# Order of the work around two feed-forward groups: statistics moved one step ahead, an earlier transposition, no filler products, changes of group, layer and ending reordered

## What was changed

The statistics of the first group move from the last step to the end of the step before it (after `queries_lo`, ahead of that step's `normalise`), and `group_power` moves ahead of the last weight split on GpSimd. In the last step the filler products (`pe.matmul` of V with itself) are dropped, `group_transpose` stands between the two `transpose_p`, `spread_sums` ahead of both `weigh_v`, `sums_out` between the two copies of probabilities and `spread` behind `group_hi`. In the change of groups, `group_scaled` and `group_low` stand ahead of `low` of chunk 4, and the two products of the rotary tables move to chunk 5 and to the next group's chunk 1. In the change of layers, the table of Exp is loaded behind `queries_hi` and the queries are rotated one chunk earlier. In the ending, `end_normalise` of the first group moves from chunk 3 to chunk 5.

```diff
@@ -1418,9 +1418,6 @@
                 last.then_inc(a_S, 1)
 
             def transpose_p(i, g):
-                if i == TILES - 1:
-                    for _ in range(2):
-                        pe.matmul(psum[0:DH, 1, 0:2 * P], V[:, 0, 0:DH], V[:, 0, 0:2 * P], start=True, stop=True, skip_group_check=True)
                 pe.wait_ge(a_exp, 2 * qn(l, i) + g + 1)
                 for j in range(2):
                     for a2 in range(2):
@@ -1473,11 +1470,11 @@
                 if l == 0 and first:
                     project_out(pe, TILES - 1)
                 transpose_p(i, 0)
+                if last:
+                    group_transpose(pe, l * FG)
                 transpose_p(i, 1)
                 if last:
-                    for _ in range(2):
-                        pe.matmul(psum[0:DH, 1, 0:2 * P], V[:, 0, 0:DH], V[:, 0, 0:2 * P], start=True, stop=True, skip_group_check=True)
-                    group_transpose(pe, l * FG)
+                    spread_sums(pe, l, i)
                 else:
                     transpose_k(pe, l, i + 1)
                 weigh_v(i, 0)
@@ -1485,7 +1482,8 @@
                     transpose_q(pe, l, i + 1)
                 if i + 2 < TILES and not late_x:
                     transpose_h(pe, l, i + 2, keys_out=i + 1)
-                spread_sums(pe, l, i)
+                if not last:
+                    spread_sums(pe, l, i)
                 weigh_v(i, 1)
                 if late_x:
                     transpose_h(pe, l, i + 2, keys_out=i + 1)
@@ -1573,11 +1571,13 @@
                 if not last:
                     squares(act, l, i + 1, 0)
                 probs(i, 0)
+                if last:
+                    sums_out(i)
                 probs(i, 1)
                 if not last:
                     values(act, l, i + 1)
                     keys_hi(act, l, i + 1)
-                sums_out(i)
+                    sums_out(i)
                 if not last:
                     queries_hi(act, l, i + 1)
                 if l == 0 and Q0 < i < Q0 + 3:
@@ -1587,7 +1587,8 @@
                 else:
                     if i + 2 < TILES:
                         shifted_hi(act, l, i + 2)
-                    spread(i)
+                    if not last:
+                        spread(i)
                 if l == LAYERS - 1:
                     if first:
                         act.activation(shifts[:, KV0:TILES], shifts[:, KV0:TILES], ACT.Copy, scale=-1.0).then_inc(m_norm, 1)
@@ -1599,9 +1600,11 @@
                 values(act, l, Q0)
                 keys_hi(act, l, Q0)
                 queries_hi(act, l, Q0)
+                act.activation(table_fence[:], mhalf8[:, 0:1], ACT.Exp)
             for i in range(Q0, TILES):
                 step(i)
             group_hi(act, l * FG, 0)
+            spread(TILES - 1)
 
             act.activation(table_fence[:], mhalf8[:, 0:1], ACT.Gelu)
             outputs(TILES - 1)
@@ -1675,8 +1678,10 @@
                         rotate(ve, l, i + 1, 1)
                     maxima(i, 1)
                 if last:
-                    group_statistics(ve, l * FG, 0)
                     group_normalise(ve, l * FG, 0)
+                    attention_residual(ve, l, i - 1)
+                    probs(i, 0)
+                    sums(i)
                 else:
                     norms(ve, l, i + 1, 1)
                     if l == 0 and first:
@@ -1684,23 +1689,26 @@
                     rotate(ve, l, i + 1, 0)
                 if late_x:
                     tail_sum(ve, i - Q0 + 2)
-                if not first:
+                if last:
+                    group_scaled(ve, l * FG)
+                    probs(i, 1)
+                elif not first:
                     attention_residual(ve, l, i - 1)
                 elif l == 0:
                     residual(ve, TILES - 1)
                 if late_x:
                     tail_x1_statistics(ve, i - Q0 + 2)
-                probs(i, 0)
                 if not last:
+                    probs(i, 0)
                     norms(ve, l, i + 1, 0)
-                sums(i)
-                probs(i, 1)
-                if not last:
+                    sums(i)
+                    probs(i, 1)
                     keys_lo(ve, l, i + 1)
                     queries_lo(ve, l, i + 1)
                 else:
-                    group_scaled(ve, l * FG)
                     group_low(ve, l * FG, 0)
+                if i == TILES - 2:
+                    group_statistics(ve, l * FG, 0)
                 if i + 2 < TILES and not late_x:
                     shifted_lo(ve, l, i + 2)
                 normalise(i)
@@ -1776,11 +1784,12 @@
                 if l == 0 and Q0 + 1 < i < Q0 + 4:
                     tail_norm(gp, i - Q0 + 1)
                 scale_q(gp, l, i)
+                if i == TILES - 1:
+                    group_power(gp, l * FG)
                 if i > Q0 + 1:
                     ffn_weights_lo(i - Q0 - 2)
                 if l == 0 and i < Q0 + 3:
                     tail_r_norm(gp, i - Q0 + 2)
-            group_power(gp, l * FG)
 
 
 
@@ -1955,9 +1964,6 @@
                             first_hi(act, l + 1)
                         if c == 4:
                             squares(act, l + 1, Q0, 1)
-                        if c == FC - 1:
-
-                            act.activation(table_fence[:], mhalf8[:, 0:1], ACT.Exp)
                     if b == 0 and c < 3 and l + 1 < LAYERS:
                         attention_weights_hi(act, l + 1, c)
 
@@ -1996,6 +2002,9 @@
                     if c == 0 and b:
                         residual(b - 1)
                     gated(G, b, c)
+                    if not last and c == 4:
+                        group_scaled(ve, G + 1)
+                        group_low(ve, G + 1, b + 1)
                     low(G, b, c)
                     if not last:
                         if c == 1:
@@ -2004,29 +2013,26 @@
                             group_statistics(ve, G + 1, b + 1)
                         if c == 3:
                             group_normalise(ve, G + 1, b + 1)
-                        if c == 4:
-                            group_scaled(ve, G + 1)
-                            group_low(ve, G + 1, b + 1)
-                        if l + 1 < LAYERS and c in (3, 5):
-                            tables(ve, l + 1, c // 4)
                         if l + 1 < LAYERS and c in (1, 5):
                             attention_weights_lo(ve, l + 1, c // 4)
+                        if l + 1 < LAYERS and c == 5:
+                            tables(ve, l + 1, 0)
                     elif l + 1 < LAYERS:
                         if c == 0:
                             attention_weights_lo(ve, l + 1, KD)
                         if c == 1:
                             first_lo(ve, l + 1)
+                            tables(ve, l + 1, 1)
                             ve.wait_ge(a_tabs, 2 * (l + 2))
                         if c == 3:
                             rotate(ve, l + 1, Q0, 1)
                         if c == 4:
                             norms(ve, l + 1, Q0, 1)
-                        if c == 5:
                             rotate(ve, l + 1, Q0, 0)
                     else:
                         if c == 1:
                             end_statistics(ve, 0)
-                        if c == 3:
+                        if c == 5:
                             end_normalise(ve, 0)
             residual(FG - 1)
 
```

## The program it belongs to

```python
def _layer(x, wqkv, qs, ksc, wo, lg, lb, w1, b1, w2, b2):
    h = shift_token(x)                     # second half of the features comes from the token before
    q, k, v = jnp.split(h @ wqkv, 3, axis=-1)
    ...                                    # 8 heads of 64, l2norm, scales, rotary_xpos
    o = local_attention(q, k, v)           # windows of 128 tokens: own and previous window
    x = x + o @ wo
    h = shift_token(x)
    mu = h.mean(-1, keepdims=True)
    var = h.var(-1, keepdims=True)
    h = (h - mu) / jnp.sqrt(var + 1e-05) * lg + lb
    h = h @ w1 + b1
    a, g = jnp.split(h, 2, axis=-1)
    h = a * jax.nn.gelu(g, approximate=False)
    return x + h @ w2 + b2

for l in range(2):
    x = _layer(x, ...)
x = x0 + _layernorm(x)
```

## Where the time went without the edit

| what | before |
|---|---|
| median of 3 runs | 378.31 us |
| profiled execution, its own time | 378.13 us |
| span of its slowest core (core 2) | 376.3 us |
| spans of the eight cores | 374.6 to 376.3 us |
| PE (TensorE) busy | 333.1 us, 89% |
| DVE (VectorE) busy | 281.3 us, 75% |
| ACT (ScalarE) busy | 226.9 us, 60% |
| POOL (GpSimd) busy | 169.9 us, 45% |
| granted clock, 196.2 to 212.95 us (last step, layer 0) | 0.90 |
| granted clock, 212.95 to 252.5 us (feed-forward, layer 0) | 1.00 |
| granted clock, 315.0 to 332.05 us (last step, layer 1) | 0.90 |
| granted clock, 365.0 to 376.3 us (ending) | 0.62 |

### Its profile

How to read it: one execution, slowest core, us unless ns; L and a number is a source line. 1 busy time by engine, 2 the same in 40 slices (tenths; PEclk the granted TensorE clock), 3 DMA queues, 4 the chain that set the end, 5 groups by cost and what they waited for, 6 DMA issues and landing times.

```text
span 376.3 us, 6648 instructions; the slowest of 8 cores (374.6 to 376.3 us)
## 1 busy us (share of the span) xinstructions
PE 333.1 (89%) x2372; PEld 272.7 (72%) x2372; DVE 281.3 (75%) x815; ACT 226.9 (60%) x505; POOL 169.9 (45%) x159
## 2 busy tenths in 40 slices
PE   7797878899899999999997898997999997989981
PEld 4485756678777867877875797985787786679871
DVE  3664877998976977889878467866797797646673
ACT  0584766778462257788875573255888886463330
POOL 1303544644563967297782030143747867002120
PEclk9987899999999999999998999998999999899995
DMA  7900005000600000000005300060000000000001
GB/s 158 354 11 0 1 19 206 0 3 0 237 0 3 1 2 0 2 2 1 2 24 177 132 14 2 6 229 2 0 3 3 1 2 23 1 2 14 2 13 57
DMA packets 4902, 16.02 MB, mean 43 GB/s; under 512 B 646, under 2 KB 2054, under 8 KB 4358
## 3 DMA queue, kind: packets, MB, share of 16 engines
q1 hardware_dynamic: 4870, 15.60, 12.3%
HBM read 14.29 MB, written 0.66 MB: 40 GB/s over the span
## 4 chain that ended last, share of the span: by engine, by line
PE 41%; DVE 31%; ACT 10%; issue 8%; POOL 7%; DMA 2%; POOLq 0%; SPq 0%; DVEq 0%; ACTq 0%
PE psum L399 7%; PE psum L401 6%; PE psum L400 6%; DVE Pm L1634 5%; DVE cacc L938 5%; PE psum L1447 4%; POOL rnk L1737 3%; PE psum L1416 2%; PE psum L583 2%; POOL rk L1741 2%; DMA stage<-w_in 2%; PE psum L1429 2%; DVE gg L1972 2%; ACT ggT_hi L1943 2%; PE psum L1423 2%
## 5 line engine op out<-in xcount | busy, mean ns | idle before, releaser
L1525 ACT ACTIVATE Pm<-Pm,nb,s8q 128x256 f32<-128x256 f32 x80 | 47.1, 591 | 13.8 <-DVE nb L1639 13.7
L399 PE MATMUL psum<-hnT_hi,w_hi 128*128 128x384 f32 (+3 forms) x88 | 28.4, 322 | 5.2 <-DVE hnT_lo L1854 5.2
L1943 ACT ACTIVATE ggT_hi<-gg 128x384 fp32r<-128x384 f32 (+3 forms) x24 | 11.3, 471 | 30.5 <-DVE gg L1972 30.5
L938 DVE SCALAR_TENSOR_TENSOR cacc<-convx,msm,cacc 128x256 f32<-128x256 f32 x36 | 26.2, 730 | 4.0 <-ACT cacc L685 3.1
L1634 DVE CUSTOM_DVE_ANT_0 Pm<-psum,mask_sets 128x256 f32<-128x256 f32 x80 | 29.1, 419 | 0.0
L399 PE MATMUL psum<-wqkv_hi,hT_hi 128*128 128x512 f32 x64 | 27.6, 432 | 1.0 <-DVE hT_lo L1318 0.9
L1725 POOL TENSOR_TENSOR t<-t 128x512 f32<-128x512 f32 x10 | 13.0, 1296 | 33.5 <-DVE t L1354 33.5
L400 PE MATMUL psum<-hnT_lo,w_hi 128*128 128x384 f32 (+3 forms) x88 | 27.2, 309 | 0.0
L401 PE MATMUL psum<-hnT_hi,w_lo 128*128 128x384 f32 (+3 forms) x88 | 27.1, 308 | 0.0
L401 PE MATMUL psum<-wqkv_hi,hT_lo 128*128 128x512 f32 x64 | 25.7, 401 | 0.0
L400 PE MATMUL psum<-wqkv_lo,hT_hi 128*128 128x512 f32 x64 | 25.7, 401 | 0.0
(11 more groups left out here) (252 smaller groups left out, 1134.1 us busy)
## 6 DMA issues: line engine op xcount, KB each, us to landing
stage<-wqkv SPq DMA_DIRECT2D x2, 1536.0 KB, 8.3
stage<-w SPq DMA_DIRECT2D x2, 1386.0 KB, 8.3
tab<-rot SPq DMA_DIRECT2D x2, 768.0 KB, 10.7
stage<-w SPq DMA_DIRECT2D x2, 768.0 KB, 9.8
stage<-w_in SPq DMA_DIRECT2D x2, 612.0 KB, 7.7
xin<-x_in SPq DMA_DIRECT2D x4, 256.0 KB, 9.0
stage<-wo SPq DMA_DIRECT2D x2, 512.0 KB, 9.2
stage<-w_out SPq DMA_DIRECT2D x1, 512.0 KB, 9.0
```

The costliest lines, as they stand in the source:

```text
L399: pe.matmul(dst, hi_w, hi_x, start=start, stop=False, skip_group_check=True)
L938: ve.scalar_tensor_tensor(acc, convx[:, c, k:k + MW], convw[:, k, c:c + 1], acc, ALU.mult, ALU.add).then_inc(m_conv, 1)
L1525: last = act.activation(Pm[:, at, :, :], Pm[:, at, :, :], ACT.Exp, bias=nb[:, head:head + 1], scale=s8q[:, head:head + 1], accum_out=rs[:, ...
L1943: act.activation(ggT_hi[0:w, c, 0:tokens(b)], gg[c % 2][0:w, 0:tokens(b)], ACT.Copy).then_inc(f_gghi, 1)
```

## Expected

Feed-forward chunks were taken as bound by TensorE, so gains carry through: 2.7 + 2.4 + 2.0 + 0.4 + 1.5 = 9.0 us, 378.3 − 9.0 = 369.3 us. Predicted 369.5 us, range 366.5 to 374.0.

## Timing with the edit

New time over old: 0.9912, so faster.

The changed kernel took 375.61 us (median of 5 runs, 373.91 to 376.57), the kernel before 378.67 us (5 runs, 377.74 to 379.58): a ratio of 0.9912, 95% interval 0.9886 to 0.9938, so the time fell by 0.9%, beyond the noise but by less than 2%. The forecast was 369.5 us (366.5 to 374.0). The profiled execution after took 375.61 us, and its slowest core (core 0) spans 373.8 us. In the whole document a run in which the cores of one die ran at a lower clock throughout is left out.

A forecast was written before the change was run, and what follows sets the result against it.

The forecast's parts named there:

- the last steps: Last attention step of each layer: earlier statistics, power and transposes, no fillers, start the up-projection sooner; 2.7 and 2.4 us gained.
- the layer change: From layer 0 to layer 1: earlier rotation removes the `rq` wait, Exp table loads while ScalarE waits; 0.4 us gained.
- the ending: End of layer 1: most of TensorE's 2.3 us wait for `ggT_lo` returns, some lost to GpSimd's addition; 1.5 us gained.
- the forecast's strongest way to slower: Output projection to first up-projection: without fillers TensorE's lower clock costs some 4 us more per layer, about 382 us; slower 0.05.
- The group change: Change of feed-forward groups, both layers: scaling before `low` and later table products take most of the `hnT_lo` waits; 2.0 us.

## Review

### Why the forecast had the direction and missed the size

The change made the kernel faster, by 3.1 us where 8.8 us were forecast. **Main cause:** GpSimd's last weight split now starts 3.4 us later (199.13 us instead of 195.76 on the same core), because the power in front of it waits for the statistics, and it holds up VectorE's small `nb` product (the scaled maxima that the exponentials need) for 2.2 us in both layers. With the split cut to one column per chunk the kernel took 370.55 us instead of 375.61: 5.1 us, the largest loss that a run shows. It is not 5.1 us of the 6.1 us that were missed, as other terms gave more than forecast: by stretches of the timeline, the last steps gave 2.6 us less than forecast, and the layer change with the step after it 2.8 us less.

**The last steps** (forecast 2.7 and 2.4 us, measured 1.6 and 0.9 us). The forecast had the moved statistics delay tile 6's normalisation, and with it the exponentials, by 1.4 us, and it had no term for GpSimd's power moving ahead of the split. This missing term is the step that failed. The normalisation did come 1.44 us later. But measured from the queries' lo part `nb` was ready after 6.10 us instead of 3.09. With the split cut short it was ready after 3.95 us, so the statistics alone make it 0.86 us later than before, less than the 1.4 us forecast, and the hold-up adds 2.15 us. The output projection is held by the same instruction, as its input `oT_lo` stands next on VectorE. Together the other terms gave more than forecast: with the split cut short the last steps took 12.46 and 12.97 us, 4.2 and 4.1 us less than before. The hint stood in the trace before: there too the split ended at 199.22 us and `nb` at 199.25 us, after 0.34 us instead of 0.16. The forecast knew of the effect, as it charged it to the ending, but did not look for it where the change moved a GpSimd instruction.

The Trainium skill (SBUF — State Buffer, "SBUF: two separate sides") describes it: VectorE and GpSimd share one pair of ports, which is "an exclusive lock, not a bandwidth split" for the instruction that starts first. This case agrees: `nb`, with two inputs in SBUF, ended 0.02 us after the split, while `bn_stats` and the normalisation of `o`, with one SBUF input each, ran beside a split in their usual 0.67 and 0.69 us.

**The clock** (the forecast's strongest way to slower: without fillers TensorE stays at the lower clock). It did fall further, from 0.90 granted to 0.78 in the last step, but not for want of fillers: with four of the six back in each last step the kernel took 379.1 us, at a granted 0.80 to 0.81. In layer 0 it went with the idle time ahead of the output projection: 2.05 us and 0.90 before; 2.90 us and 0.86 on seven of eight cores with the split cut short; 4.2 us and 0.76 to 0.77 with the power put back behind the split; 5.05 us and 0.77 to 0.78 in the changed kernel. With ten filler products in that gap the clock stayed at 1.00 and the last steps fell by 0.84 and 1.53 us, less than half of the 2.6 and 3.2 us that the split cut short gained.

**The group change** (forecast 2.0 us) gave 2.27 us, as reasoned: the waits for `hnT_lo`, 1.6 and 0.7 us, are gone. Which of its two edits did it was not tested.

**The layer change** (forecast a gain of 0.4 us) lost 1.31 us, and the step after it 1.09 us more. The failed step is "the earlier rotation removes the 0.6 us wait for `rq`": it does, but the rotation's three instructions on VectorE, 1.34 us together, stand ahead of the last chunk's gate, GpSimd's product for the keys stretches that chunk's subtraction from 0.42 to 0.97 us, and TensorE waits 1.5 us for it instead. With the rotation put back alone the kernel took 373.46 us, 2.1 us less. Of this 0.52 us lies in the layer change. The step after it fell by 0.87 us and layer 1's last step by 0.7 us, but that the rotation did this is not shown: with the rotation left as changed and only the power put back, the step after the layer change took 14.68 us instead of 15.57 as well. Of the 0.8 us that remain in the layer change against the kernel before, 0.3 to 0.4 us show as a longer wait of TensorE for the first group's residual (0.2 us before, 0.5 to 0.6 after) and 0.4 us as a new wait for GpSimd's product for the keys. The other product of the rotary tables, 1.0 us of VectorE that moved into this stretch ahead of chunk 2's gate, is a likely reason for the second; it was not put back, so this stays open.

**The ending** (forecast 1.5 us) gave 2.34 us. About 1.7 us came as reasoned: with the normalisation and GpSimd's addition gone from chunk 4, its subtraction takes 0.43 us instead of 1.30. The last residual was not slowed by GpSimd's addition beside it (0.69 us as before). The other 0.7 us were luck: the last down projection ran at a granted 1.00 on the core read, where it had run at 0.50, and the forecast had no term for that.

**The slowest core.** The stretches named here sum to a gain of 4.7 us by the median of the eight cores; the slowest core kept 3.1 to 3.6 us of it. In the profiled execution before, two cores that had reached layer 0's attention steps about 3.5 us or more after the earliest took tile 3's step of layer 1 in 13.55 us and the last one in 15.5, where others took 14.5 and 17.0, and so caught up 2.5 us; their granted clock in 315 to 331 us was 1.00 against 0.89. After, all cores took 15.57 and 16.0 to 16.3 us, and none caught up. That this holds for most executions was not shown.

### What to carry to other kernels

When an edit moves an instruction on GpSimd, lay its new interval beside VectorE's timeline and look for instructions with two SBUF inputs, or small one-input additions within SBUF, on the critical chain: here a 128x4 product waited for all that was left of the GpSimd instruction. A VectorE instruction that takes longer than its twin and ends with a GpSimd instruction is that hold-up, and moving the long instruction may only move the hold-up to another victim. Before an instruction is placed ahead of an in-order engine's gate to remove one wait, add its length to the chain behind that gate.

### What the runs showed of the hardware

- The one-input addition of the statistics (128x3, f32, SBUF to SBUF) was held up as well: with GpSimd's power put back behind the split it took 1.50 us beside the split, against 0.17 us without it.
- The same program's step takes different times on different cores of one execution, and these go with the granted clock. Tile 3's step of layer 1 took 13.55 us at 1.00 on two cores of the kernel before and 14.5 us at 0.88 on the other six. With the power put back behind the split it took 14.6 us at 0.88 to 0.89 on six cores and 15.58 us at 0.79 to 0.80 on two; in the changed kernel it took 15.57 us at 0.79 to 0.81 on all eight. The two 15.58 us cores had also been slower ahead of it (26.1 to 26.2 instead of 25.3 us). The Trainium skill (TensorE: Matmul & The Clock Gate, "What's actually happening") says that the window by which the clock is judged runs freely, not from the kernel's start. Two values on cores of one execution agree with that, though no run shows what sets them apart.
- The fall of the clock by itself cost 0.84 us of 15.03 in layer 0's last step and 1.53 us of 16.12 in layer 1's: with `nb` held up as before, but TensorE kept busy ahead of the projection, the granted clock was 1.00 instead of 0.78 and 0.79.
